# Two tiles' gate and mixing steps reordered on four engines, and the first weight piece split in two

**Profile.** The page is one execution under the profiler, slowest core; times in us unless marked ns, Lnnn a source line. Parts: engine busy times, 40 slices in busy tenths (PEclk is TensorE's granted clock), DMA queues, the critical chain, the costliest instruction groups (busy, mean ns, idle before and its releaser), DMA issues.

```text
span 279.2 us, 4138 instructions
## 1 busy us (share of the span) xinstructions
PE 248.4 (89%) x1384; PEld 238.3 (85%) x1384; DVE 177.2 (63%) x440; ACT 104.1 (37%) x229; POOL 9.2 (3%) x27
## 2 busy tenths in 40 slices
PE   8999999999996987979878898779987799787994
PEld 6899998999986986969868898669987699787993
DVE  2997483899996555466564465654558545576654
ACT  4587577374723133140342213422233223223130
POOL 3000044000000000000000000000000000000000
PEclk9999999999997999899999799997999979999999
DMA  6999675244306200462005600254003540044003
GB/s 175 411 366 335 233 275 165 72 153 174 129 0 213 91 0 0 153 200 100 0 36 193 223 0 2 76 189 187 0 0 112 188 152 0 1 152 151 2 5 146
DMA packets 12173, 35.31 MB, mean 126 GB/s; under 512 B 2560, under 2 KB 2944, under 8 KB 12160
## 3 DMA queue, kind: packets, MB, share of 16 engines
q1 hardware_dynamic: 12160, 35.15, 36.4%
HBM read 26.73 MB, written 8.39 MB: 126 GB/s over the span
## 4 chain that ended last, share of the span: by engine, by line
PE 64%; DVE 17%; issue 7%; ACT 6%; DMA 4%; DVEq 0%; ACTq 0%; POOL 0%; POOLq 0%
PE z_ps L1335 8%; PE z_ps L1336 8%; PE z_ps L1337 8%; PE o_ps L1347 3%; DMA w_nat<-wn_in 3%; PE s_ps L1335 3%; PE s_ps L1336 3%; PE s_ps L1337 3%; ACT xt_hi L621 2%; PE t_ps L1219 2%; DVE z_lo L947 2%; PE z_ps L1140 2%; PE z_ps L1141 2%; PE o_ps L1164 2%; PE z_ps L1142 2%
## 5 line engine op out<-in xcount | busy, mean ns | idle before, releaser
L617 ACT ACTIVATE s_hi<-s_raw 128x512 fp32r<-128x512 f32 x24 | 15.1, 631 | 53.3 <-DVE s_raw L956 53.3
L1347 PE MATMUL o_ps<-z_hi,blk_hi 128*128 128x366 f32 (+1 forms) x29 | 11.1, 381 | 25.4 <-DVE z_lo L947 13.6
L1347 PEld LDWEIGHTS o_ps<-z_hi,blk_hi 128*128 128x128 f32 x29 | 5.6, 192 | 30.0 <-issue 24.9
L1140 PE MATMUL z_ps<-w_hi,xt_hi 128*128 128x366 f32 (+1 forms) x88 | 30.2, 344 | 0.0
L1141 PE MATMUL z_ps<-w_lo,xt_hi 128*128 128x366 f32 (+1 forms) x88 | 29.4, 334 | 0.0
L1142 PE MATMUL z_ps<-w_hi,xt_lo 128*128 128x366 f32 (+1 forms) x88 | 29.2, 332 | 0.0
L980 DVE TENSOR_TENSOR out_sb<-o_ps,x_nat 128x366 f32<-128x366 f32 (+1 forms) x29 | 14.6, 519 | 18.3 <-PE o_ps L1164 18.3
L965 DVE TENSOR_TENSOR xt_lo<-xt_raw,xt_hi 128x1024 fp32r<-128x1024 f32 x11 | 13.5, 1225 | 17.6 <-ACT xt_hi L621 17.6
L1037 DVE TENSOR_TENSOR u<-u,z_ps 128x366 f32<-128x366 f32 x18 | 9.6, 533 | 21.5 <-PE z_ps L1337 21.5
L621 ACT ACTIVATE xt_hi<-xt_raw 128x1024 fp32r<-128x1024 f32 x11 | 11.6, 1052 | 23.4 <-PE z_ps L1337 23.4
L1337 PE MATMUL z_ps<-w_hi,xt_lo 128*128 128x366 f32 x48 | 18.2, 379 | 0.0
(11 more groups left out here) (233 smaller groups left out, 677.8 us busy)
## 6 DMA issues: line engine op xcount, KB each, us to landing
x_nat<-x_in SPq DMA_DIRECT2D x16, 512.0 KB, 4.3
xt_raw<-xt_in SPq DMA_DIRECT2D x14, 512.0 KB, 4.0
out<-out_sb SPq DMA_DIRECT2D x14, 512.0 KB, 2.9
w_nat<-wn_in SPq DMA_DIRECT2D x8, 512.0 KB, 4.3
w_raw<-wext_in SPq DMA_DIRECT2D x8, 366.0 KB, 9.3
w_raw<-wext_in SPq DMA_DIRECT2D x4, 364.0 KB, 6.2
xt_raw<-xt_in SPq DMA_DIRECT2D x4, 256.0 KB, 5.7
out<-out_sb SPq DMA_DIRECT2D x2, 329.0 KB, 2.5
```

Of the source, the lines that this page charges most:

```text
L1140: nc.tensor.matmul(dst, hi, w_cols(w_hi, g, k), start=(k == 0), stop=False)
L1347: nc.tensor.matmul(dst, blk_hi[:, parity, :], hi, start=True, stop=False, skip_group_check=True)
```

**Timings so far.**

| what | value |
|---|---|
| three runs, median | 280.64 us (280.05 to 281.18) |
| the profiled execution | 280.91 us |
| its span | 279.2 us |
| PE busy | 248.4 us, 89% of the span |
| PE's weight loads (PEld, beside the matmuls) | 238.3 us |
| DVE, ACT, POOL busy | 177.2, 104.1, 9.2 us |
| mean granted clock of PE | 0.968 |
| loads and stores | 35.3 MB, 126 GB/s over the span |

**Task.**

```python
x: (32, 64, 1024)                       # 32 samples, 64 channels, 1024 wide
h = gelu(embedding @ W0 + b0); h = gelu(h @ W1 + b1)
att = softmax(h @ W2 + b2)              # (32, 8)
agg_w = einsum('bk,koi->boi', att, weight); agg_b = att @ bias_k
y = einsum('boi,bih->boh', agg_w, x) + agg_b[:, :, None]
xf = y.reshape(-1, 1024)
gate = softmax(xf @ gate_W.T), top 2 of 8 experts, weights normed
out = x + xf @ W_base.T + lora(xf, A, B, gate) * 2.0
```

**Patch.** Five edits in `pair`, on PE, ACT and DVE, and one at the start.

1. PE, in all pairs but the first: both halves of `z_zero(0)` run ahead of the mixing of the previous even tile's group 2 (before, one ahead and one behind).
2. PE: product 1 goes ahead of the mixing into o_ps[0] (before, behind it). The counts of z halves that the mixings wait for follow the new order of `zz_high`.
3. ACT and DVE: the two blocks of each parity are made apart, parity 0 right after z_hi of the even tile's group 0, parity 1 later; the sums s1 to s4 and some of the z halves change places around them. On ACT the u2 copy goes ahead of z_hi of the odd tile.
4. ACT: `xx_high(j, 1)` goes ahead of z_hi(u2), with a wait for product 6 instead of product 7.
5. ACT and DVE: the halves of z_ps[1] (group 1) and, on ACT, one `tt_copy` go ahead of the halves of the next pair's even x.
6. At the start the first weight piece is loaded, rounded and subtracted as two chunks of 364 columns, each with its semaphore, and PE starts on the first chunk; the last four filler matmuls are dropped.

```diff
-            load_w(0)
+            for k in range(PC):
+                sp.dma_start(w_cols(w_raw, 0, k), w_cols(wext, 0, k)).then_inc(w0_loaded[k], 16)
...
                 else:
+                    act.wait_ge(p_done, NP * q - 1)
+                    xx_high(j, 1)
                     act.wait_ge(u_done, NU * q)
                     zz_high(q - 1, 5, u2[:, :], 2)
-                    act.wait_ge(p_done, NP * q)
-                    xx_high(j, 1)
-                ss_high(q, 1)
-                if not first:
-                    act.wait_ge(oo_done, NO * q - 2)
-                    zz_high(q - 1, 6, c22[:, :], 2)
-                ss_high(q, 2)
+                    ss_high(q, 1)
                 act.wait_ge(zz_done, 2 * q + 1)
                 if first:
                     act.wait_ge(o_done, G * (2 * J0 - 1) + 1)
                 zz_high(q, 1, bank_z[:, 0:WIDTH[0]], 0)
                 if first:
-                    act.wait_ge(t_lo_ready, 8)
-                ss_high(q, 3)
+                    act.wait_ge(o_done, G * (2 * J0 - 1))
+                else:
+                    act.wait_ge(oo_done, NO * q - 2)
+                bb_high(2 * j, 0)
+                if not first:
+                    zz_high(q - 1, 6, c22[:, :], 2)
+                ss_high(q, 2)
                 if first:
+                    act.wait_ge(t_lo_ready, 6)
+                    ss_high(q, 1)
                     act.wait_ge(o_done, G * 2 * J0)
                 else:
                     act.wait_ge(oo_done, NO * q)
-                bb_high(2 * j, 0)
                 bb_high(2 * j + 1, 1)
+                if first:
+                    act.wait_ge(t_lo_ready, 8)
+                ss_high(q, 3)
+                ss_high(q, 4)
+                act.wait_ge(p_done, NP * q + 1)
+                if not first:
+                    act.wait_ge(zz_lo, NO * q - 1)
+                nc.scalar.activation(u2[:, :], bank_a[:, 0:WB], ACT.Copy).then_inc(p1_copied, 1)
                 act.wait_ge(zz_done, 2 * q + 2)
                 act.wait_ge(oo_done, NO * q + 1)
                 zz_high(q, 2, bank_c[:, 0:WIDTH[0]], 0)
-                ss_high(q, 4)
-                act.wait_ge(p_done, NP * q + 1)
-                if not first:
-                    act.wait_ge(zz_lo, NO * q)
-                nc.scalar.activation(u2[:, :], bank_a[:, 0:WB], ACT.Copy).then_inc(p1_copied, 1)
...
                 act.wait_ge(p_done, NP * q + 5)
+                zz_high(q, 3, bank_a[:, 0:WB], 1)
+                tt_copy(q, 0)
                 if not last:
                     xx_high(j + 1, 0)
-                zz_high(q, 3, bank_a[:, 0:WB], 1)
-                tt_copy(q, 0)
                 tt_copy(q, 1)
...
+            for k in range(PC):
+                dve.wait_ge(w0_loaded[k], 16)
+                nc.vector.tensor_copy(w_cols(w_hi, 0, k), w_cols(w_raw, 0, k)).then_inc(w0_hi_ready, 1)
+                dve.wait_ge(w0_hi_ready, k + 1)
+                nc.vector.tensor_tensor(w_cols(w_lo, 0, k), w_cols(w_raw, 0, k), w_cols(w_hi, 0, k).bitcast(F32),
+                                        ALU.subtract).then_inc(w0_lo_ready if k < PC - 1 else w_lo_ready, 1)
...
-            warm(4)
-
...
-            first_z(0, 0)
+            pe.wait_ge(x01_lo_ready, 1)
+            pe.wait_ge(w0_lo_ready, 1)
+            z_group(0, 0, 0, chunks=range(1), bank_free=True)
+            pe.wait_ge(w_lo_ready, 1)
+            z_group(0, 0, 0, chunks=range(1, PC), bank_free=True)
...
-                z_zero(0, range(HK))
                 if first:
+                    z_zero(0, range(HK))
                     o_group(2 * J0 - 1, 1, 2)
                     lora_groups(2 * J0 - 1)
                     z_zero(0, range(HK, KC))
                 else:
+                    z_zero(0, range(KC))
                     mixed(o_ps[2], 0, 2, NO * q - 1)
                     lora_out(o_ps[2], 0, 2)
-                    z_zero(0, range(HK, KC))
...
                 z_zero(1, range(HK, KC))
+                if first:
+                    pe.wait_ge(z_lo_ready, G * 2 * J0)
+                else:
+                    pe.wait_ge(u_done, NU * q - 1)
+                product(bank_a, x_part(0, 0), w_part(1, 0), stop=False)
                 pe.wait_ge(bb_lo, 4 * q + 2)
...
-                mixed(o_ps[0], 0, 0, NO * q + 1)
-                if first:
-                    pe.wait_ge(z_lo_ready, G * 2 * J0)
-                else:
-                    pe.wait_ge(u_done, NU * q - 1)
-                product(bank_a, x_part(0, 0), w_part(1, 0), stop=False)
+                mixed(o_ps[0], 0, 0, 1 if first else NO * q)
```

More of the change, by code:

```diff
@@ L196, in build @@
         xn_loaded = [sem("xn_loaded_even"), sem("xn_loaded_odd")]
-        w_loaded = [sem(f"w_loaded{n}") for n in range(PIECES)]
+        w_loaded = [None] + [sem(f"w_loaded{n}") for n in range(1, PIECES)]
         out_stored = [sem("out_stored_even"), sem("out_stored_odd")]
@@ L214, in build @@
         agg_ready = sem("agg_ready")
+        w0_loaded = [sem("w0_loaded_chunk0"), sem("w0_loaded_chunk1")]
         w0_hi_ready = sem("w0_hi_ready")
+        w0_lo_ready = sem("w0_lo_ready")
         w_hi_ready = sem("w_hi_ready")
@@ L711, in w_low @@
             def w_low(n):
-                dve.wait_ge(w0_hi_ready if n == 0 else w_hi_ready, max(n, 1))
+                dve.wait_ge(w_hi_ready, n)
                 nc.vector.tensor_tensor(piece(w_lo, n), piece(w_raw, n), piece(w_hi, n).bitcast(F32),
@@ L1060, in pair @@
                     zz_low(NO * q - 1, u2[:, :], 2)
-                    dve.wait_ge(xt_loaded[0], 16 * j)
-                    dve.wait_ge(xt_loaded[1], 16 * j)
                     dve.wait_ge(s_lo_ready, NS * q)
-                    ss_add(q, 1)
-                    empty(NO * q - 3, o_ps[2], 0, 2)
[L1066 to L1070, removed]
+                dve.wait_ge(xt_loaded[0], 16 * j)
+                dve.wait_ge(xt_loaded[1], 16 * j)
+                ss_add(q, 1)
+                dve.wait_ge(s_added, NS * q + 1)
+                ss_add(q, 2)
+                zz_low(1 if first else NO * q, bank_z[:, 0:WIDTH[0]], 0)
+                if first:
+                    bb_low(q, 2 * j, 0)
+                    add_out(J0 - 1, 1)
+                    t_low(3, 0)
+                    t_low(3, 1)
+                    ss_low(q, 2)
+                    ss_low(q, 1)
+                else:
+                    empty(NO * q - 3, o_ps[2], 0, 2)
+                    bb_low(q, 2 * j, 0)
+                    zz_low(NO * q + 1, c22[:, :], 2)
                     dve.wait_ge(xn_loaded[1], 16 * j)
@@ L1074, in pair @@
                     empty(NO * q - 1, o_ps[1], 1, 1)
+                    ss_low(q, 1)
+                    ss_low(q, 2)
+                dve.wait_ge(s_lo_ready, NS * q + 2)
+                ss_add(q, 3)
+                if not first:
                     empty(NO * q, o_ps[2], 1, 2)
-                ss_low(q, 2)
-                dve.wait_ge(s_lo_ready, NS * q + 1)
-                ss_add(q, 3)
-                bb_low(q, 2 * j, 0)
                 bb_low(q, 2 * j + 1, 1)
@@ L1083, in pair @@
                 ss_add(q, 4)
+                ss_low(q, 4)
                 zz_low(NO * q + 2, bank_c[:, 0:WIDTH[0]], 0)
-                ss_low(q, 4)
                 dve.wait_ge(p_done, NP * q + 2)
@@ L1098, in pair @@
                                             ALU.subtract).then_inc(last_lo, 1)
-                else:
+                zz_low(NO * q + 3, bank_a[:, 0:WB], 1)
+                if not last:
                     xx_low(2 * q + 2, 0)
-                zz_low(NO * q + 3, bank_a[:, 0:WB], 1)
                 dve.wait_ge(p_done, NP * q + 6)
@@ L1382, in pair @@
                     pe.wait_ge(emptied, NO * q - 3)
-                    mixed(o_ps[2], 1, 2, NO * q)
+                    mixed(o_ps[2], 1, 2, NO * q + 1)
                     lora_out(o_ps[2], 1, 2)
                 z_zero(1, range(HK, KC))
+                if first:
+                    pe.wait_ge(z_lo_ready, G * 2 * J0)
+                else:
+                    pe.wait_ge(u_done, NU * q - 1)
+                product(bank_a, x_part(0, 0), w_part(1, 0), stop=False)
                 pe.wait_ge(bb_lo, 4 * q + 2)
```

15 lines of the change are left out of this document (removed).

**Estimate beforehand.** PE, nearly always busy from 12 us on, loses time to waits in the six pairs and clock dips behind them. 280.91 - 25.8 - 6.8 - 2.5 + 1.7 - 0.5 = 247.0 us; range 243.5 to 255, with 0.65 up to 250.

**Outcome.** Run time went down by 11.6%.

| | median of the runs | range, number of runs |
|---|---|---|
| before | 280.67 us | 280.05 to 281.18, 4 |
| changed | 248.31 us | 246.00 to 249.61, 4 |

The ratio is 0.884 (95% interval 0.877 to 0.891). The profiled execution of the changed kernel took 249.61 us (span 247.9 us, mean granted clock 0.993).

The account below looks back on a forecast made before the run.

Parts of the forecast that it names:

- A: PE's wait ahead of the mixing into o_ps[0]: goes in pairs two to six, 9.87 us saved.
- B: PE's wait ahead of the tile's mixing into o_ps[1], five times: goes, 5.18 us saved.
- C: PE's wait between the even tile's z halves, ahead of the mixing into o_ps[2], five times: goes, 10.75 us saved.
- The wait that moves to t_ps: Ahead of the mixing into t_ps: 2.25 us idle expected in the first pair; rival, in every pair, up to 264.5, chance 0.15.
- The dips go with the waits: Pairs: four clock dips follow waits that are gone, so they go too, 4 x 1.70 = 6.8 us saved.
- The rival that they stay: Pairs: the clock falls for a reason other than these waits; four dips back, 253.8 us, chance 0.12.
- Slower, as dense work is throttled: PE without pauses gets the low clock more often, 1.70 us a stretch; slower from 20 stretches on, chance 0.02.
- Start, 0.5 gained: First weight piece in chunks: PE starts at 7.0 instead of 8.22 us; 0.5 us taken, bounds +1.1 and -1.7.
- The rival of the late rise: At the start the clock rises late: 2.2 us more, 249.2 us, chance 0.06.
- The first pair's dip, 1.70: First pair: one clock dip after the new wait of 2.25 us ahead of the mixing into t_ps, +1.70 us.
- The first pair's gain, 2.51: First pair: the mixing into t_ps comes at 90.05 instead of 92.56 us, 2.51 us gained.

Follow-up runs that it names:

- A alone: The kernel before with only product 1 ahead of the mixing into o_ps[0] and the blocks made singly and sooner: 262.94 us, ratio 0.936.

**Why the prediction was right.**

It gave 247.0 us, 243.5 to 255.0; 248.31 was measured. Against the profiled execution (249.61):

**Right.** *A, B and C.* The waits went as forecast. Their price was 25.8 us with four dips at 1.70, 32.6 in all; the five later pairs fell by 167.94 - 136.16 = 31.8. The waits at 0.23 more each stand to a tenth (the table above); the 0.8 that is missing is the dips' price, 4 x 1.5 = 6.0 instead of 6.8. The step that failed is the one that took half of the dip's 3.41 us, from the granted clock; counting matmuls within it gives 1.5.
*The wait that moves to t_ps, in the first pair only*: 2.16 instead of 2.25, cover in the later pairs 0.77 instead of 0.7.
*The dips go with the waits.* The rival that they stay is refuted: none is in the five later pairs of the changed kernel.
*Slower, as dense work is throttled*: refuted. From 93.02 on PE runs without a pause, and the clock line shows no dip down to the end.

**Wrong, in four terms that partly cancel.**
*Start, 0.5 gained.* Nothing was gained. The first real matmul came at 7.34 (7.0 forecast, 8.22 before), but PE's timeline shows its matmuls at the slow pace until 12.6 us:

```profile
12.02 0.51 PE L1149 MATMUL o_ps<-w_hi,xt_hi 128*128 128x364 f32 x1
...
12.99 0.40 PE L1262 MATMUL s_ps<-ident,att_rep 32*128 32x32 f32 x2
```

Before, a matmul takes 0.33 again from 11.94 on. Less its wait, PE would have been at this mixing in the step of tile 2 at 46.83 - 0.47 = 46.36 before and at 48.63 - 2.31 = 46.32 after: of the early start 0.04 us arrived. The rival of the late rise named this with 2.2 lost; it was the gain that was lost, no more, and where the pace was full from the start (the start edit alone) PE waited for x_lo, w_lo and the attention weights, and then for the z_hi behind the row sum, instead. The term took its end from PE alone and not from what feeds the second tile.
*The late load, not in the sum.* 1.84 more of waiting, 1.80 in the start of that matmul, and 1.5 for the dip behind it: 3.3. Moving the row sum gave 3.0 back. The trace of before shows the wait at 0.47 us, and I passed over it as small. What ends it is a transfer: over the eight profiled executions with the row sum in its place, PE's wait was 0.47 to 2.84 us, and from the issue of the load to the row sum it was 4.1 to 6.4 us.
*The first pair's dip, 1.70.* Four profiled executions have this wait of 2.16 or 2.17 us (changed, without the start edit, A alone, row sum moved), and only in the last a dip follows. The prediction took it as likely from six A waits of 1.81 to 3.06 us; the sixth, at 255.88, is 1.41 us, so it was four of five.
*The first pair's gain, 2.51*: 92.56 + 3.3 - 93.02 = 2.84, 0.3 more. PE had made up these 0.3 us ahead of the pair: at the z product that starts at 73.59 before it was 3.03 behind (76.62), so the pair itself gained 2.57, as forecast.
Together: 247.0 + 3.3 + 0.8 - 1.7 + 0.5 - 0.3 = 249.6, the profiled execution. The mechanism was right for the pairs, but that the number came within 0.5% of the median is in part luck: the load was not foreseen, and the dip counted in the first pair makes up for half of it. The runs at 246.0 to 248.8 have mean clocks of 0.993 to 0.996, nearly that of the profiled one (0.993), so a dip more or less does not explain most of the 3.6 us between the four; the load is a candidate, not shown.

**What stays open**: why the load lands late in some executions, and why one wait of 1.8 to 2.9 us brings a dip and the next does not.

**What to carry to other kernels.**

Where an engine waits several times in a loop for short work of others, put its own ready work ahead of the wait and the short work ahead of the long one in the feeder's queue; then read the thinnest cover left, since the next wait starts there. Price parts that touch a shared loss (here the clock) together and not one by one. A small wait that a transfer ends is a warning, not a small term: take the work that is not needed yet out of its queue ahead of what is.
